# Moving half of z3's statistics out of the z12 stage, column loads ahead of z3 loads, and seven multiplies from GpSimd to VectorE

### What does this kernel compute?

```python
a, b_, c = _ln(z1), _ln(z2), _ln(z3)          # over the 64 channels
z12 = _lin(a, l1) * sigmoid(_lin(a, g1))
z13 = _lin(a, l2) * sigmoid(_lin(a, g2))
p2  = _lin(b_, l3) * sigmoid(_lin(b_, g3))
p3  = _lin(c, l4) * sigmoid(_lin(c, g4))
t1 = einsum('bikc,bkjc->bijc', p2, z12)       # triangle 1
t2 = einsum('bikc,bjkc->bjic', p3, z13)       # triangle 2
z = elu(sigmoid(_lin(a, g5)) * _lin(_ln(t1 + t2), l5))
out = x1 + z
```

### Which lines change?

The statistics of z3's chunks 0 to 3 are taken at z12's even steps up to 22, those of 4 and 5 in steps 24 to 29, and those of 6 and 7 during triangle 1. Chunks 4 to 7 of z3 are loaded to ring slots between z12's and z13's chunks. The loads of z3's chunks 0 to 3 stand behind z12's chunks 1, 2, 5 and 7. Units 12, 15, ..., 30 of z12 are shifted by GpSimd and multiplied by VectorE. Two transposes of z13, with their copies, and the square root of z3's variance move into triangle 1.

```diff
+        DVE_SCALES = [UNITS_SET + e for e in range(12, UNITS_SET, 3)]
+        DVE_LEAD = 3
+        Z3_IN_B = CHUNKS_SET // 2
+        Z3_AFTER = {CHUNKS_SET + 1: 0, CHUNKS_SET + 2: 1, CHUNKS_SET + 5: 2, CHUNKS_SET + 7: 3}
+        Z3_THIRDS = {**{2 * t: t for t in range(3 * Z3_IN_B)}, **{24 + t: 3 * Z3_IN_B + t for t in range(6)}}
+        Z3_IN_TRIANGLE = range(Z3_IN_B + 2, CHUNKS_SET)
+        ROOT_3_AFTER, TURN_AFTER = 6, (8, 9)
...
-        s_order = [0, 1, 2, 3, *(("x", k) for k in X_S), *range(4, last_p2), *range(CHUNKS_SET, 4 * CHUNKS_SET)]
+        s_order = [0, 1, 2, 3, *(("x", k) for k in X_S), *range(4, last_p2), *range(CHUNKS_SET, 2 * CHUNKS_SET),
+                   *(("z3", k) for k in range(Z3_IN_B, CHUNKS_SET)), *range(2 * CHUNKS_SET, 4 * CHUNKS_SET)]
...
-            return set_of(unit) in (P2, Z12) and unit not in BY_DVE
+            return set_of(unit) in (P2, Z12) and unit not in BY_DVE and unit not in DVE_SCALES
...
+                    elif isinstance(before, tuple) and before[0] == "z3":
+                        sp.wait_ge(s3_bn, before[1] + 1)
...
-                for k in range(2):
-                    load(CHUNKS_SET + k)
-                for k in range(CHUNKS_SET):
-                    load_z3(k)
-                    if 2 + k < CHUNKS_SET:
-                        load(CHUNKS_SET + 2 + k)
+                for n in range(CHUNKS_SET, 2 * CHUNKS_SET):
+                    load(n)
+                    if n in Z3_AFTER:
+                        load_z3(Z3_AFTER[n])
+                for k in range(Z3_IN_B, CHUNKS_SET):
+                    load(("z3", k))
...
+                        if g in turn_after:
+                            turn(Z13 * UNITS_SET + turn_after.index(g))
...
-                for u in range(2):
-                    turn(Z13 * UNITS_SET + u)
                 pe.wait_ge(gated, SLOT0[Z13])
-                triangle(A, channel_major, B, quad_major, z_1)
+                triangle(A, channel_major, B, quad_major, z_1, TURN_AFTER)
...
-                for u in range(2):
-                    copy_turned(Z13 * UNITS_SET + u)
-                act.wait_ge(s3_var, 1)
-                act.activation(rstd_3, rstd_3, ACT.Sqrt, bias=eps, scale=1.0 / C).then_inc(s3_root, 1)
-
                 for g in range(NTRI):
                     act.wait_ge(tri, g + 1)
                     act.activation(group_ap(g), group_sums(g), ACT.Copy).then_inc(z_1, 1)
+                    if g == ROOT_3_AFTER:
+                        act.wait_ge(s3_var, 1)
+                        act.activation(rstd_3, rstd_3, ACT.Sqrt, bias=eps, scale=1.0 / C).then_inc(s3_root, 1)
+                    if g in TURN_AFTER:
+                        copy_turned(Z13 * UNITS_SET + TURN_AFTER.index(g))
...
                         step = 8 * wb + e
-                        k, third = step // 3, step % 3
-                        if k < CHUNKS_SET:
+                        if step in Z3_THIRDS:
+                            k, third = Z3_THIRDS[step] // 3, Z3_THIRDS[step] % 3
                             z3_stats(k, range((0, 12, 22)[third], (12, 22, RUNS)[third], 2))
                         for k in range(2):
                             gate_z12(SLOT0[Z12] + wb * COLS // 2 + 2 * e + k)
+                        if UNITS_SET + step + 8 + DVE_LEAD in DVE_SCALES:
+                            scale(UNITS_SET + step + 8 + DVE_LEAD)
+                for k in Z3_IN_TRIANGLE:
+                    z3_stats(k, range(0, RUNS, 2))
                 for u in range(SCALE_FIRST):
                     scale(Z13 * UNITS_SET + u)
-                    if u == 2:
+                    if u == 7:
                         z3_norm()
```

More of the change, by code:

```diff
@@ L388, in load @@
                     if isinstance(what, tuple):
-                        src = io["x"][:, what[1] * CHUNK:(what[1] + 1) * CHUNK]
+                        src = io[what[0]][:, what[1] * CHUNK:(what[1] + 1) * CHUNK]
                     else:
@@ L573, in project_z12, with triangle @@
                     ins.then_inc(proj, 1)
-                def triangle(lhs, of_lhs, rhs, of_rhs, kept):
+                def triangle(lhs, of_lhs, rhs, of_rhs, kept, turn_after=()):
                     for g in range(NTRI):
@@ L896, in z3_stats @@
                     for r in runs:
-                        if r == 0:
+                        if r == 0 and k < Z3_IN_B:
                             dve.wait_ge(s3_l[k % 2], 16 * (k // 2 + 1))
-                        ins = pair_stats(tuples[k % 2], r, s3[k % 2], r * C)
+                        elif r == 0:
+                            loaded(dve, ("z3", k))
+                        src = s3[k % 2] if k < Z3_IN_B else S[slot_of["z3", k]]
+                        ins = pair_stats(tuples[k % 2], r, src, r * C)
                     if runs[-1] == RUNS - 2:
```

### Where does the old version spend its time?

The page is one execution under the profiler, slowest core; times in us unless marked ns, Lnnn a source line. Parts: engine busy times, 40 slices in busy tenths (PEclk is TensorE's granted clock), DMA queues, the critical chain, the costliest instruction groups (busy, mean ns, idle before and its releaser), DMA issues.

```text
span 491.3 us, 9664 instructions; the slowest of 8 cores (479.0 to 491.3 us)
## 1 busy us (share of the span) xinstructions
PE 410.8 (84%) x3472; PEld 320.2 (65%) x3472; DVE 369.0 (75%) x942; ACT 276.3 (56%) x574; POOL 272.8 (56%) x246
## 2 busy tenths in 40 slices
PE   0687754897999699898989899999999998992893
PEld 0266644332333588677768899888888887992892
DVE  2888887786999864797866620599999984799795
ACT  1055562274667666776657533666666664233694
POOL 0699592150516549949997000468777740760397
PEclk9997796698999789999989899999999998997898
DMA  8969993099999627289994100444444405507835
GB/s 226 329 239 295 342 337 131 0 262 324 289 310 295 231 64 281 96 267 316 338 322 165 44 0 1 161 133 149 163 173 173 158 17 105 155 0 179 250 141 202
DMA packets 48598, 94.12 MB, mean 192 GB/s; under 512 B 18724, under 2 KB 35494, under 8 KB 40872
## 3 DMA queue, kind: packets, MB, share of 16 engines
q1 hardware_dynamic: 27304, 72.54, 45.5%
q10 hardware_dynamic: 21248, 20.97, 13.4%
HBM read 68.34 MB, written 25.17 MB: 190 GB/s over the span
## 4 chain that ended last, share of the span: by engine, by line
PE 51%; DMA 13%; DVE 12%; POOL 12%; ACT 5%; issue 4%; SPq 1%; ACTq 1%; POOLq 0%; DVEq 0%
PE ps L557 18%; PE ps L541 12%; PE ps L582 8%; DVE arena L873 6%; PE ps L572 6%; DMA arena<-z 4%; DMA arena<-x 4%; PE ps L627 3%; POOL arena L492 3%; POOL arena L471 3%; POOL arena L468 3%; POOL arena L520 2%; DMA arena<-x_cols 2%; DMA arena<-matrices 2%; DMA x_rows<-arena 1%
## 5 line engine op out<-in xcount | busy, mean ns | idle before, releaser
L468 POOL TENSOR_TENSOR arena<-arena 128x512 f32<-128x512 f32 x126 | 145.1, 1167 | 163.4 <-DVE arena L891 83.0
L557 PE MATMUL ps<-arena 64*128 64x128 f32 x1536 | 116.9, 295 | 1.1 <-ACT arena L711 1.1
L557 PEld LDWEIGHTS ps<-arena 64*128 64x128 f32 x1536 | 98.2, 196 | 17.9 <-issue 16.1
L541 PE MATMUL ps<-arena 128*128 128x128 f32 x512 | 87.7, 298 | 19.4 <-ACT arena L711 13.2
L936 DVE TENSOR_TENSOR arena<-ps,arena 128x512 f32<-128x512 f32 x80 | 55.0, 688 | 50.5 <-ACT arena L719 49.8
L719 ACT ACTIVATE arena<-ps 128x512 f32<-128x512 f32 x96 | 57.4, 598 | 63.0 <-PE ps L557 50.6
L541 PEld LDWEIGHTS ps<-arena 128*128 128x128 f32 x512 | 57.7, 148 | 40.3 <-issue 22.1
L711 ACT ACTIVATE arena<-ps 128x512 f32<-128x512 f32 x128 | 75.8, 595 | 6.9 <-PE ps L541 6.5
L471 POOL TENSOR_TENSOR arena<-arena 128x512 f32<-128x512 f32 x62 | 66.7, 1076 | 4.9
L627 PE MATMUL ps<-arena 128*128 128x512 f32 x128 | 63.4, 640 | 6.7 <-ACT arena L783 6.4
L873 DVE BATCH_NORM_STATS2 arena<-arena 128x6 f32<-128x128 f32 x256 | 54.0, 279 | 14.9 <-DMA arena<-z 14.8
(11 more groups left out here) (116 smaller groups left out, 399.5 us busy)
## 6 DMA issues: line engine op xcount, KB each, us to landing
arena<-z SPq DMA_DIRECT2D x24, 1024.0 KB, 7.5
arena<-x SPq DMA_DIRECT2D x16, 1024.0 KB, 20.5
x_cols<-arena ACTq DMA_DIRECT2D x16, 512.0 KB, 4.5
x_rows<-arena ACTq DMA_DIRECT2D x16, 512.0 KB, 6.5
arena<-x_cols SPq DMA_DIRECT2D x8, 1024.0 KB, 8.2
arena<-x_rows SPq DMA_DIRECT2D x8, 1024.0 KB, 5.1
sg_d<-arena ACTq DMA_DIRECT2D x16, 256.0 KB, 7.8
arena<-x_cols SPq DMA_DIRECT2D x16, 256.0 KB, 6.0
```

The source lines that it names most:

```text
L468: pool.tensor_tensor(x, x, factor_ap(unit, shift_p, shift_3, shift_x), ALU.add).then_inc(shifted, 1)
L541: ins = pe.transpose(bank[unit % 2][:, t * P:(t + 1) * P], x[:, t * TILE:(t + 1) * TILE], ident)
L557: ins = pe.matmul(o, x, w, start=True, stop=True)
```

### What were the times without the change?

| | |
|---|---|
| median of 3 runs (range) | 493.04 us (491.33 to 493.8) |
| profiled execution | 493.08 us |
| span of the slowest core (3), of all | 491.3 us, 479.0 to 491.3 us |
| granted TensorE clock, core 3 | 0.929 |
| busy PE, DVE, ACT, POOL | 84%, 75%, 56%, 56% |
| z12's projections in the chain | 203 to 273 us |
| triangle 1 | 276 to 306 us |

### What happened to the run time?

New time over old: 0.9861, so faster.

The changed kernel takes 486.53 us (median; 485.99 to 486.85) against 493.29 us (491.33 to 493.8): 6.8 us less, a ratio of 0.9861 with a 95% interval of 0.9829 to 0.9892. Some executions of each kernel are slower, most of them with a lower granted clock on four of the eight cores, and the medians and ratios here leave them out. A ratio is estimated with its interval and can differ a little from the quotient of two medians.

What follows compares the result with a forecast made beforehand. z12 was taken as paced by TensorE, 2.08 us per step, when the other engines keep up. Gains and losses of 5.8 - 4 + 0.5 = 2.3 us, perhaps 3 as z3 waits vanish, gave 490.0 us, range 486.0 to 493.5.

Steps and rivals of the forecast that it cites:

- the first 24 steps: z12's two projections and a transpose per step: most of 8.3 us back, 2.5 us returned in stalls, gain 5.8 us.
- the last eight steps: End of z12, 10.77 us before: VectorE would have about 14.7 us of work there, so plus 4 us.
- the passage to the triangle: Two z13 transposes leave the place ahead of the triangle (1.75 us) and enter it (1.1 to 1.2): gain 0.5 at best.
- the loss: z12's first 24 steps: 49.9 us at TensorE's pace against about 58 us in the chain, 8.3 us to win back.
- stalls: z12's first 24 steps: VectorE's heavy steps need about 3.4 us against 2.08, returning some 2.5 us.
- a load of x1 columns standing behind a z3 load that waits: z12: chunk 12's load, issued at 209.77, lands near 219.9; GpSimd idles 6.43 us and a transpose is 1.46 us late.
- GpSimd's rate: z12: GpSimd needs some 2.15 us per unit and cannot catch up; seven multiplies leave it.
- the number of statistics on VectorE: z12's first 24 steps: 12 thirds of statistics, on every second step, instead of 24.
- z13 was to start in time: Triangle of 29.58 us: VectorE has about 20 us of statistics, multiplies and norm, so Z13 should start in time.
- the case in which the kernel ends slower: VectorE's waits and ring slots held by z3 delay last steps and Z13's loads together: about 497 us, chance 0.11.

### Why was the prediction right in direction and too small?

The forecast was 490.0 us, 3 us less than before; the kernel takes 486.53 us, 6.8 us less. Two things give the time back. The main one in the slowest core's trace is traffic: in core 3, 13 loads of 1 MB landed during z12's first 24 steps, and now 9 do. Two of z3's moved behind these steps, and two of z13's with them, which follow z3's in the queue. The DMA engines of core 3 had been 0.98 to 1.00 busy from 215 to 251 us, and x1 column loads took 10.1 to 13.5 us to land; the engines are now 0.63 to 0.82 busy, and TensorE works 35.8 of those 36 us instead of 31.3. The second is that two transposes of z13 left the place ahead of triangle 1, where TensorE had waited for VectorE and its clock then fell. In core 3 the first 24 steps gain 6.3 us, the last eight lose 1.8, and the passage with the triangle gains 2.2: together 6.7 us.

What failed in the prediction's sum is above all two terms: the last eight steps were to cost 4 us and cost 1.8, and the passage to the triangle was to gain 0.5 us and gains 2.15. These two make up 3.9 us, about all that was missing. The largest gain was sized nearly right and explained wrongly.

- **The first 24 steps were to gain 5.8 us.** From the first to the last transpose of z12, core 3 took 55.4 us and now takes 49.1 us: 6.3 us less, and 4.4 us less in the median core. The size is nearly right. Its two parts are not: the loss was taken as 8.3 us, from a stretch that ended one wait and one projection inside the 25th step; from the first to the last transpose it was 7.6 us (55.4 against 23 steps of 2.08). And 2.5 us were to come back as stalls, where 1.3 us did.
- **The reason given was a load of x1 columns standing behind a z3 load that waits, GpSimd's rate, and the number of statistics on VectorE.** With the order of the loads changed alone, the kernel before took 492.92 us against 493.3 us, and z12 stayed at 67.45 us: the wait for x1 columns went, 4.1 to 6.9 us in the cores, and VectorE's waits for z3, 2.1 to 3.8 us, stayed and sufficed. With the seven multiplies given back to GpSimd the changed kernel took 486.27 us. With the statistics' number put back on top of that by instructions on a constant tile, 13.6 us of VectorE's time, z12 stayed at 64.2 us. With 4 MB of copies added instead, z12 went from 64.25 to 74.75 us and the kernel to 501.85 us, 1.2% over the kernel before. So full DMA engines cost this stretch its time, by the waits and by the clock that fell behind one of them (0.86 from 251 to 263 us in core 3), and less traffic is what freed it. The prediction had the rows for it (a 1 MB load took 10.13 us to land and another 11.44) and read them as lateness of issue; the DMA share of that stretch was in the page of the profile.
- **Of two loads issued together the second lands last.** A z3 load issued at 209.39 us landed 6.3 us later, and the x1 column load issued 0.38 us behind it took 10.13 us. The Trainium skill, "DMA: Bandwidth & Descriptors", section "Queues, rings and completion order", says that on each DMA engine descriptors are consumed in ring order, though a later one may finish its write before an earlier one; the trace agrees with the order in this pair.
- **The order matters once the statistics are spread.** With z3's chunks 2 and 3 loaded as early as before, the changed kernel took 512.85 us: a load that waits for statistics that end later holds up the columns for up to 15 us. The order is what makes the move possible, not what gains.
- **VectorE's work was to return 2.5 us in stalls, the seven multiplies in it.** The multiplies cost 0.75 us (z12 65.0 against 64.25 us with them on GpSimd). Steps of an estimated 3.4 us of VectorE's work follow on lighter ones, and the three pairs of PSUM banks (TensorE's output buffers) that z12's projections use in turn give room for that; the room itself was not measured.
- **The last eight steps were to lose 4 us.** They lose 1.8 us. This is the largest term that was mis-sized. VectorE's work there was put at 14.7 us; it measures 13.5 us in core 3, and the steps take 14.2 us. But the 14.7 us were set against 10.77 us, a piece of the chain that began at 262.17, after the steps' first projection and a wait of 0.77 us; the whole had taken some 12.4 us.
- **The passage to triangle 1 was to gain 0.5 us.** It gains 2.15 us: the gap between z12's last projection and the triangle's first product goes from 3.55 to 1.4 us, and the triangle does not grow by the two transposes. In core 3 TensorE had stood idle for 1.7 us, at a granted clock of 1.00, and the next 4.4 us ran at 0.61, a mean of its 1.2 and 2.4 GHz levels. With the transposes inside, the clock stays at 1.00, and that pays for them. The cores tell the two apart: all eight had idled 1.7 us there, and six then ran the next 4.4 us at 0.61 to 0.67 and gain 2.1 to 2.4 us over gap and triangle together, while the two whose clock stayed at 1.00 gain 0.7 us. So the covered wait is worth 0.7 us, near the 0.5 foreseen, and the clock, which the prediction did not count, some 1.5 us more. The Trainium skill, "TensorE: Matmul & The Clock Gate", section "Part 1: The HAM clock gate", says that idleness takes the array to 1.2 GHz and work releases it; the trace agrees in six of eight cores, whose triangles took 29.2 to 30.1 us, while two took 28.4 us. Moved alone, the transposes take the kernel before to 489.38 us, ratio 0.9908 (0.9863 to 0.9952).
- **z13 was to start in time, with about 20 us of VectorE's work in the triangle.** It did, and the case in which the kernel ends slower did not come: 1.55 us lie between the triangle's last product and z13's first, as before. The work was more, 24 us in core 3, as the 11 multiplies took 1.31 us each instead of 0.87.
- **The slowest core counts.** The median core gained 4.1 us between z12's and z13's start. Core 3 had 104.34 us, the most of all, and now has 97.58 us. In the profiled executions the stretch spread over 3.8 us among the cores before and over 0.9 us now; a late landing strikes each core at another step and by another length, and the maximum over eight cores picks the worst. The prediction took one core's rows and did not think of the others.

What stays open: the two parts do not add up exactly. The transposes alone gave 3.9 us by the medians, more than half of the whole 6.8, and 2.15 us by the trace; z12's length with them was 66.45 us where 67.3 was expected, and no wait explains that beyond scatter. How much each deferred MB is worth was not measured. Nor was another effect of the same edit kept apart: with a third of a chunk's statistics at every second step instead of every step, a z3 load into one of the two buffers has some 12.5 us to land instead of 6.2 (six and three steps of 2.08 us, an estimate), and the loads that VectorE waited for had taken about 11 us. The added copies show that this room alone does not save z12 when the DMA engines are full; no run took traffic away and left the statistics as dense as before.

### What carries over to other kernels?

When the DMA engines are full over a stretch, as here at a share of 0.98 to 1.00, changing the order of loads may take away one wait and leave another that costs as much; move whole loads to a stretch that has room, and then check that no load which waits for slow work stands ahead of one that is urgent. Work put on an engine that is busy for 70 to 90% of the time cost little or nothing here, with a few buffers between it and the bound engine, so compare with the engine's waits and not with its busy share. Keep work that waits for another engine away from the start of a dense stretch of TensorE: the idle time costs itself, and in six of eight cores here a slow clock came behind it that cost twice as much.

### What did the runs show of the hardware that was not expected?

- With 16 DMA engines at 0.98 to 1.00 from 215 to 251 us, a 1 MB load of x1 columns took 11.9 us at the median to land (core 3, 200 to 262 us, before); at 0.6 to 0.8 it took 6.1 us.
- 1.7 us of idle TensorE was followed by 4.4 us at a granted clock of 0.61 in core 3; in core 1 an idle time of 1.72 us was not, and its triangle took 28.4 us. The same kernel has both.
- Four DRAM-to-DRAM copies of 1 MB, which no engine waited for, made ScalarE wait 8.8 to 15.6 us for its own stores, against 0.8 to 3.3 us in the kernel before.
- VectorE at 32.3 of 36 us did not hold TensorE up at all: z12 was 64.2 us with it and 64.25 us at 23.7 to 25.1 us of 36.
